# Moving basis combinations and one preparation to an earlier place in a four-part graph network kernel on one core

## The chip, the core and the metric

The kernel runs on one core of one Trainium2 chip. A core has TensorE (PE, matmuls and transposes; its weight loads are listed as PEld), VectorE (DVE), ScalarE (ACT), GpSimd (POOL) and SyncE (SP, which issues DMAs here), and 16 DMA engines. The engines run their own instruction lists and wait for each other on semaphores. The metric is the device time of one execution in microseconds (us), as the median of several runs.

## The reference, cut to what matters

Four graph networks follow each other on 625 nodes of 512 features and 10,000 edges. `x`, `src` and `dst` are given, `dst` sorted. Each part takes the normed and rectified `x` and adds its result to `x`.

```python
h = relu(layernorm(x));  x = x + L0(h)     # edge attention, then a feed-forward net
h = relu(layernorm(x));  x = x + L1(h)     # continuous filters per edge
h = relu(layernorm(x));  x = x + L2(h)     # 3 layers of directed mean aggregation
h = relu(layernorm(x));  x = x + L3(h)     # 2 relational layers with 30 bases

# L0, heads of 64:
qkv = layer_norm(node) @ Wqkv + bqkv
a = einsum(q[src], k[dst]) + dist_attn + path_attn        # a logit per edge and head
e = exp(a - segment_max(a, dst)[dst]);  sa = e / segment_sum(e, dst)[dst]
agg = segment_sum(v[src] * sa, dst);  x = agg @ Wo + bo;  ...feed-forward, + b2

# L2, each of 3 layers (W_self has three 512x512 parts ws, sf, sb):
h = relu(h @ ws.T + (mean_in(h) @ W_fwd.T) @ sf.T + (mean_out(h) @ W_bwd.T) @ sb.T)

# L3, each of 2 layers:
w = einsum('rb,bio->rio', att, basis)                     # 2 relations from 30 bases
x' = sum over edges of sigmoid(x_j @ gate[r]) * x_j @ w[r] + x @ root + bias
```

What depends on weights alone is computed in the kernel too, and beside the rest: the 15 "preparations" of L2's weights and the combinations of L3's bases.

## The kernel before, in words

Nodes are tiled as 5 chunks of 128, edges as 84 tiles of 128. Every engine has one list of instructions, written out by hand in program order, and the order in each list is the whole schedule: an engine stands still at a wait, with everything behind it. What the change touches stands in the first quarter of the program.

**Sort.** The edges are put in places by chunk of destination. TensorE makes name tables for 20 groups (`sort_names`, L1775, 8 matmul records a group) in two slots of PSUM, and DVE reads each group (`inner_ranks`, L1175, 4 instructions a group, 8 records with the reading of the sums). Group g may be made when group g-2 has been read: `pe.wait_ge(s_names_used, g - 1)`. After each 4 groups DVE computes 16 columns of places (`places`, L1234 to L1240). POOL scatters the edges' rows with 80 indirect DMAs (L727), each batch of 16 once its places are there.

**Projections.** Between the sort's steps TensorE does the projections of q and k. Its list there is: names of groups 4 to 7, transposes of the normed input, lookup 2, names of groups 8 to 11, `project(0)` (L1878, q), lookup 3, names of 12 to 15, `project(1)` (L1878, k), lookup 4, names of 16 to 19, and then `dense` (L1897): all pairs' logits, 20 products, which ACT and DVE copy out (L902, L1304) and SP stores as 10 blocks of 1,280 KB (`pair_d`, L593). Then comes v (L1905), 5 chunks in two slots of PSUM. DVE adds its bias (L1314), and chunk m is made when chunk m-2 has been added.

**Preparations.** `EARLY` lists 15, in this order: sf0 ws0 cf0 sb0 ws1 cb0 sf1 ws2 cf1 sb1 cb1 sf2 cf2 sb2 cb2. Those with s or w are 16 transposes (L1822), those with c are 16 products of 128x512 (L1820, two records each). A c product needs the s before it copied out by ACT (L869). Each reads 1,024 KB; SP issues the first three loads once v is made, and ACT issues the load of n+3 when it has copied n out. In PSUM each takes half of the banks. `ASKING = 14` of them stand ahead of the logits' transposes on TensorE. The 15th, cb2, is cut in three pieces (`prepare_last`, L1804), which stand between the steps of the logits' maximum.

**Combinations.** `combine_run` sums L3's 30 bases of the second layer, lower half, with two factors each: DVE does two instructions of 128x1024 a base (L1335, L1341) into `acc_run`, from three buffers `bas_run`, which SP fills (L583, 512 KB each) as they come free. All of it stands on DVE behind the v additions and the edges' ids (L1319 to L1326), and ahead of the logits (L1356).

**Logits and messages.** POOL gathers the logits of the edges (L740, 84 DMAs) and then the rows of v (L749, a ring of 21). DVE scales the logits, TensorE transposes them (L1921), DVE scans for the maxima of segments (L1363 to L1377), TensorE turns the ends of the scans (L1928), DVE joins them (L1383 to L1404), TensorE turns the carries (L1933), DVE scans again, TensorE transposes back (L1938), ACT takes exponentials (L916, L917), and the loop of messages begins (L1956, L1976 on TensorE, L1424 on DVE).

**Last part.** In L3 every matrix is split into a rounded upper and a rest, and `three` (L2160) sums three fast products. The bias of the first of L3's layers goes in as a product of one row in full f32 ahead of each chunk's sums (L2185, `rows` row 0); the second's is added to `xs` by one POOL instruction (L804), while the first of the two layers runs. The rests are made by DVE (`rest_of_side`, L1652).

## Time and profile before

| what | value |
|---|---|
| runs of before | 1354.73, 1359.07, 1360.41 us, median 1359.07 |
| profiled execution | 1360.03 us, of which the span of the trace is 1358.3 |
| busy, share of the span | PE 86%, PEld 61%, DVE 63%, ACT 32%, POOL 31% |
| chain that ended last, by engine | PE 57%, DVE 17%, DMA 11%, ACT 5% |
| moved by DMA | 187.82 MB, mean 138 GB/s |

Stages of the span, read from the busy time of each engine in each stretch:

| stretch, us | what runs | PE busy | DVE busy | DMA share |
|---|---|---|---|---|
| 46 to 106 | sort, q and k | 54.70 | 24.51 | 0.12 |
| 106 to 147 | all pairs | 28.22 | 31.88 | 0.75 |
| 147 to 167 | v | 19.84 | 8.03 | 0.54 |
| 167 to 303 | preparations, combinations | 95.48 | 75.75 | 0.98 |
| 303 to 337 | logits, cb2 | 21.88 | 24.03 | 0.47 |
| 337 to 468 | messages | 114.21 | 89.18 | 0.52 |
| 885 to 1358 | L2 and L3 | most of it | | |

A share of the whole span says little here, because the stages have different limits. What a change in one stage is worth is read from that stage: what each engine waited for, and which wait ended last.

### The profile page before, as it was taken

The page shows a single profiled execution, that of the slowest core. Times are in us where ns is not written, and L with a number is a line of the kernel's source. Part 1 is how long each engine was busy: PE and PEld are TensorE (multiplying, and loading weights), DVE is VectorE, ACT ScalarE, POOL GpSimd, SP SyncE. Part 2 cuts the span into 40 slices and gives each one's busy share as a digit, 9 for nine tenths or more (in the row PEclk, how much of TensorE's full clock was granted, in tenths as well). Part 3 has the DMA queues.
Part 4 walks back from the last instruction along what each step waited for, and adds up shares of the span by engine and source line. Part 5 has one row for each costly group of instructions (what it writes and reads, how often), then busy time and mean ns, then how long its engine had stood idle before and what let it go on. Part 6 is the DMA issues. An engine that isn't in the chain of part 4 may idle for free.

```text
span 1358.3 us, 15202 instructions
## 1 busy us (share of the span) xinstructions
PE 1174.0 (86%) x5421; PEld 822.1 (61%) x5440; DVE 862.2 (63%) x1405; ACT 436.0 (32%) x618; POOL 424.6 (31%) x405
## 2 busy tenths in 40 slices
PE   5597768847997799999897998899799998989996
PEld 4364344423543477544457997568587886778884
DVE  7618425767775649786569996636869697482211
ACT  2315121212111722100328995543232324233320
POOL 3878677772774001110037771000000000010000
PEclk8799888977999899999978999999799999899898
DMA  6215799994764024531124112034545554222001
GB/s 213 54 12 193 232 383 344 332 341 172 244 180 123 31 78 128 193 99 63 49 48 147 43 44 97 1 112 165 184 147 208 176 195 172 102 84 102 0 0 38
DMA packets 74337, 187.82 MB, mean 138 GB/s; under 512 B 14423, under 2 KB 17468, under 8 KB 69029
## 3 DMA queue, kind: packets, MB, share of 16 engines
q1 hardware_dynamic: 45044, 100.34, 21.3%
q0 software_dynamic: 21600, 64.66, 15.8%
q10 hardware_dynamic: 7632, 22.02, 4.4%
q8 instruction: 38, 0.62, 0.2%
q14 instruction: 23, 0.18, 0.0%
HBM read 149.93 MB, written 36.97 MB: 138 GB/s over the span
## 4 chain that ended last, share of the span: by engine, by line
PE 57%; DVE 17%; DMA 11%; ACT 5%; issue 5%; POOL 2%; SPq 2%; ACTq 0%; DVEq 0%; PEldq 0%
PE ps L2160 25%; DMA work<-in_L_gnn_basis 7%; PE ps L2065 5%; PE ps L2123 4%; PE ps L2055 4%; PE ps L1976 3%; DVE aux L1676 3%; PE ps L1878 3%; DVE work L1341 2%; POOL aux L749 2%; PE ps L2035 2%; DMA pair_d<-aux 2%; PE ps L1851 2%; DMA xs<-in_x 2%; PE ps L2108 2%
## 5 line engine op out<-in xcount | busy, mean ns | idle before, releaser
L2160 PE MATMUL ps<-work_r,hT_r 128*128 128x512 f32 x600 | 195.9, 408 | 2.1 <-DVE att_r L1648 1.4
L2160 PEld LDWEIGHTS ps<-work_r,hT_r 128*128 128x128 f32 x600 | 114.9, 194 | 32.9 <-issue 4.7
L2160 PE MATMUL ps<-work_r,att_r 128*128 128x512 f32 x300 | 121.2, 404 | 0.0
L727 POOL DMA_INDIRECT etab_d<-aux,edge x80 | 99.2, 1241 | 49.2 <-issue 49.2
L1652 DVE TENSOR_TENSOR bT_r<-bT,fT_r 128x512 fp32r<-128x512 f32 x50 | 38.7, 774 | 106.7 <-ACT fT_r L1065 106.7
L1676 DVE SCALAR_TENSOR_TENSOR aux<-aux,attb 128x1024 f32<-128x1024 f32 x84 | 103.1, 1278 | 2.4 <-DMA aux<-in_L_gnn_basis 2.4
L1341 DVE SCALAR_TENSOR_TENSOR work<-work,attb 128x1024 f32<-128x1024 f32 x58 | 72.0, 1296 | 42.1 <-DMA work<-in_L_gnn_basis 42.1
L2160 PE MATMUL ps<-fT_r,wA_r 128*128 128x512 f32 x250 | 87.0, 416 | 10.8 <-DVE bT_r L1652 10.8
L740 POOL DMA_INDIRECT lg<-pair_d,reli x84 | 86.2, 1026 | 29.1 <-issue 25.3
L1976 PE MATMUL ps<-work,hT_r 128*128 128x512 f32 x168 | 85.5, 642 | 8.8 <-DVE work L1424 6.5
L1820 PE MATMUL ps<-wA 128*128 128x512 f32 x160 | 77.3, 646 | 16.0 <-DMA wA<-in_L_gnn_W_bwd 6.2
L1494 DVE TENSOR_SCALAR work<-iota,srcf,flag 128x640 bf16<-128x640 f16 x168 | 64.3, 447 | 37.8 <-PE ps L2036 37.6
L2160 PE MATMUL ps<-fT_r,aux_r 128*128 128x512 f32 x250 | 80.7, 400 | 3.6 <-DVE bT_r L1652 3.6
L2123 PE MATMUL ps<-work_r 128*128 128x256 f32 x280 | 70.3, 288 | 10.3 <-DVE wA_r L1582 10.3
L749 POOL DMA_INDIRECT aux<-v_d,srcx x64 | 70.4, 1100 | 19.5 <-issue 18.6
L2065 PE MATMUL ps<-wA,aux 128*128 128x512 f32 x160 | 73.1, 599 | 1.3 <-issue 1.3
L2123 PE MATMUL ps<-wA_r,work_r 128*128 128x256 f32 x280 | 69.3, 288 | 0.0
L782 POOL DMA_DIRECT2D work<-early_d x9 | 5.4, 602 | 200.3 <-PE ps L2160 134.4
L1820 PEld LDWEIGHTS ps<-wA 128*128 128x128 f32 x160 | 32.6, 207 | 57.7 <-issue 46.3
L2160 PEld LDWEIGHTS ps<-work_r,att_r 128*128 128x128 f32 x300 | 58.1, 194 | 14.4
L2160 PEld LDWEIGHTS ps<-fT_r,wA_r 128*128 128x128 f32 x250 | 49.4, 197 | 26.1 <-DVE bT_r L1652 12.7
L778 POOL DMA_INDIRECT fT<-u_d,dstx x36 | 40.6, 1127 | 77.4 <-DMA u_d<-bT 66.7
(396 smaller groups left out, 2646.0 us busy)
## 6 DMA issues: line engine op xcount, KB each, us to landing
aux<-in_L_gnn_basis SPq DMA_DIRECT2D x44, 512.0 KB, 3.9
work<-in_L_gnn_basis SPq DMA_DIRECT2D x30, 512.0 KB, 9.5
fT<-in_L_gnn_basis POOLq DMA_DIRECT2D x24, 512.0 KB, 4.4
wA<-in_L_gnn_basis SPq DMA_DIRECT2D x22, 512.0 KB, 3.9
work<-early_d POOLq DMA_DIRECT2D x9, 1024.0 KB, 5.9
wA<-in_L_gnn_W_self ACTq DMA_DIRECT2D x7, 1024.0 KB, 14.9
pair_d<-aux SPq DMA_DIRECT2D x5, 1280.0 KB, 14.0
early_d<-work ACTq DMA_DIRECT2D x5, 1024.0 KB, 16.9
```

The costliest lines, as they stand in the source:

```text
L727: pool.indirect_dma_start(out=etab_d, out_offset=bass.IndirectOffsetOnAxis(ap=row[:, t:t + 1], axis=0), in_=etab[:, t, :], in_offset=None) ...
L740: pool.indirect_dma_start(out=lg[:, t, :], out_offset=None, in_=pair_d, in_offset=bass.IndirectOffsetOnAxis(ap=reli[:, t:t + 1], axis=0)). ...
L749: pool.indirect_dma_start(out=ring[t % RING], out_offset=None, in_=v_d, in_offset=bass.IndirectOffsetOnAxis(ap=srcx[:, t:t + 1], axis=0)). ...
L1341: ins = dve.scalar_tensor_tensor(acc_run[:, r], bas_run[b % 3], factor, acc_run[:, r], ALU.mult, ALU.add)
L1494: last = dve.tensor_scalar(hotS[:, 4 * k + j, :], iota16[:, :], srcf[:, at], flag[:, r, at], ALU.is_equal, ALU.mult)
L1676: ins = dve.scalar_tensor_tensor(acc[:, r], bas[u], factor, acc[:, r], ALU.mult, ALU.add)
L1820: last = pe.matmul(to[:, k], w[:, o, k * P:(k + 1) * P], early_s[:, o, :], start=o == 0, stop=o == K4 - 1)
L1976: pe.matmul(ps[:, bass.ds(c * 512, D)], one, msg[:, j, :], start=False, stop=False, skip_group_check=True)\
L2055: last = pe.matmul(o, w, h[:, k, nodes], start=k == i == 0, stop=(k, i) == (K4 - 1, 2))
L2065: last = pe.matmul(plan.slot(ps, "ffn2", m), node(g1T, j, m), w2s[:, j, :], start=j == 0, stop=j == 15)
L2123: last = pe.matmul(ps[:, 512 * m:512 * m + NF], hotL[k][:, j, m * P:(m + 1) * P], part[:, 4 * k + j, :], start=False, stop=False)
L2160: last = pe.matmul(o, lhsT, rhs, start=start and n == 0, stop=stop and n == 2)
```

## The change

It has three parts.

1. **Combinations.** Of the 30 bases, 0 to 5 are now combined behind `places(1)` and 6 to 11 behind `places(2)`, in DVE's list. Bases 12 to 15 stand one each behind the first four additions of v, and 16 to 29 where all stood. SP's loads of 0 to 11 stand ahead of its stores of pairs, those of 12 to 16 between these stores and the first loads for the preparations, and the rest behind the load of `Wo`. `acc_run` and the first buffers lie elsewhere in `work`, and so do the logits' scratch rows.
2. **Preparations.** `ASKING` is 15: cb2 is an ordinary preparation ahead of the logits' transposes, and `prepare_last` is gone.
3. **Biases.** Both of L3's biases are split by DVE into a rounded upper and a rest, two rows of `rows_r`, while the first layer of L2 runs. They go in as one product of two rows in the fast format ahead of each chunk's sums, in both of L3's layers (L2185's place). POOL's addition (L804) and DVE's wait for it are gone.

The core of the diff:

```diff
-ASKING = 14
+ASKING = 15
+AHEAD_RUN = 12
@@ SP: loads @@
+            load_run(range(AHEAD_RUN))
             for n in range(2 * NC):
                 ...
+            sp.wait_ge(s_place, 5)
+            load_run(range(AHEAD_RUN, AHEAD_RUN + 5))
             sp.wait_ge(s_pre_job, pre.number("v", NC - 1))
             ...
-            sp.wait_ge(s_place, 5)
-            load_run(range(3))
             sp.wait_ge(s_v_out, 16)
             ...
-            load_run(range(3, NBASE))
+            load_run(range(AHEAD_RUN + 5, NBASE))
@@ POOL @@
-                if l == LAYERS - 1:
-                    pool.wait_ge(s_norm, seen(5))
-                    pool.wait_ge(s_l3par, 6 * 16)
-                    pool.tensor_tensor(xs[:, :, :], xs[:, :, :], rows[:, 1, :]..., ALU.add).then_inc(s_added, 1)
@@ DVE: sort @@
             inner_ranks(range(4, 8))
             places(1)
+            dve.wait_ge(s_attb, 32)
+            combine_run(range(6))
             inner_ranks(range(8, 12))
             places(2)
+            combine_run(range(6, AHEAD_RUN))
             inner_ranks(range(12, 16))
@@ DVE: v @@
                 dve.tensor_tensor(vf[:, m, :], pre.slot(ps, "v", m)[:, 0:D], bv, ALU.add).then_inc(s_pre_dve, 1)
+                if m < NC - 1:
+                    combine_run([AHEAD_RUN + m])
@@ DVE: where all stood @@
-            combine_run()
+            combine_run(range(AHEAD_RUN + NC - 1, NBASE))
@@ DVE: first layer of L2 @@
+                    step(dve.tensor_copy(ones_r, ones[0:2, :]))
+                    for j in range(2):
+                        step(dve.tensor_copy(bias_upper, rows[0:2, j, :]))
+                        step(dve.tensor_tensor(rows_r[0:2, j, :], rows[0:2, j, :], bias_upper, ALU.subtract))
+                        step(dve.tensor_copy(rows_r[0:1, j, :], bias_upper[0:1]))
@@ PE: own @@
-                if l == 3:
-                    pe.wait_ge(s_l3par, 6 * 16)
-                    pe.matmul(o, ones[0:1, :], rows[0:1, 0, :], start=True, stop=False)
+                if l >= 3:
+                    pe.matmul(o, ones_r, rows_r[0:2, l - 3, :], start=True, stop=False)
```

VectorE's list in the sort, from the reading of the groups 4 to 7 to that of the groups 12 to 15, first before (L1175 is `inner_ranks`, L1234 and L1240 open and close `places`):

```order
L1175 SCALAR_TENSOR_TENSOR ps,edge<-ps,edge,earlier 125x125 x16
L1234 TENSOR_TENSOR work<-ps,work 125x512
...
L1240 SCALAR_TENSOR_TENSOR edge<-edge 125x16
L1175 SCALAR_TENSOR_TENSOR ps,edge<-ps,edge,earlier 125x125 x16
L1234 TENSOR_TENSOR work<-ps,work 125x512
...
L1240 SCALAR_TENSOR_TENSOR edge<-edge 125x16
L1175 SCALAR_TENSOR_TENSOR ps,edge<-ps,edge,earlier 125x125 x16
```

and the same stretch of the changed kernel, whose line numbers are its own (L1173 is `inner_ranks`, L1281 and L1287 `combine_run`):

```order
L1173 SCALAR_TENSOR_TENSOR ps,edge<-ps,edge,earlier 125x125 x16
L1232 TENSOR_TENSOR work<-ps,work 125x512
...
L1238 SCALAR_TENSOR_TENSOR edge<-edge 125x16
L1281 TENSOR_SCALAR work<-work,attb 128x1024 x2
L1287 SCALAR_TENSOR_TENSOR work<-work,attb 128x1024 x10
L1173 SCALAR_TENSOR_TENSOR ps,edge<-ps,edge,earlier 125x125 x16
L1232 TENSOR_TENSOR work<-ps,work 125x512
...
L1238 SCALAR_TENSOR_TENSOR edge<-edge 125x16
L1287 SCALAR_TENSOR_TENSOR work<-work,attb 128x1024 x12
L1173 SCALAR_TENSOR_TENSOR ps,edge<-ps,edge,earlier 125x125 x16
```

Twelve instructions of combining now stand ahead of the reading of the groups 8 to 11, and twelve ahead of that of the groups 12 to 15.

TensorE's list from the last preparations to the start of the messages, before (L1822 and L1820 prepare, L1804 is cb2, L1921 to L1938 are the logits' transposes):

```order
L1822 MATMUL ps<-ident,wA 128x128 x16
L1921 MATMUL ps<-ident,work 112x128 x12
L1804 MATMUL ps<-wA 128x512 x8
L1928 MATMUL ps<-ident,ends 1x112 x5
L1804 MATMUL ps<-wA 128x512 x4
L1933 MATMUL ps<-ident,work 112x1 x2
L1804 MATMUL ps<-wA 128x512 x4
L1938 MATMUL ps<-ident,work 128x112 x6
```

and now:

```order
L1820 MATMUL ps<-ident,wA 128x128 x16
L1818 MATMUL ps<-wA 128x512 x16
L1919 MATMUL ps<-ident,work 112x128 x12
L1924 MATMUL ps<-ident,ends 1x112 x5
L1928 MATMUL ps<-ident,work 112x1 x2
L1932 MATMUL ps<-ident,work 128x112 x6
```

The 16 products of cb2 stand in one piece ahead of the logits' transposes, which follow each other with nothing between.

VectorE's list at the additions of v (L1331) in the changed kernel, where one row of five additions stood before:

```order
L1331 TENSOR_TENSOR aux<-ps,wA 128x512
L1287 SCALAR_TENSOR_TENSOR work<-work,attb 128x1024 x2
L1331 TENSOR_TENSOR aux<-ps,wA 128x512
L1287 SCALAR_TENSOR_TENSOR work<-work,attb 128x1024 x2
L1331 TENSOR_TENSOR aux<-ps,wA 128x512
```

A base is combined behind each of the first four additions.

## Rows read from the trace of the kernel before

**Rows 1.** Windows, all engines; columns: stretch, length, busy (count), PEclk, DMA share, GB/s.

```profile
167.00:303.00 136.00, 95.48 (x304) 50.50 (x304) 75.75 (x79) 26.17 (x14) 102.38 (x101) 0.86 0.98 349
```

**Rows 2.** The chain that ended last, in order of time: start, length, what.

```profile
291.39 10.86 DMA work<-in_L_gnn_basis
```

**Rows 3.** Timeline of PE, sort and projections: start, length, what [idle before <-releaser].

```profile
49.48 3.72 PE L1775 MATMUL ps<-ident,edge 125*125 125x125 f32 x16 [15.49 <-DVE ps L1175]
...
59.78 2.21 PE L1775 MATMUL ps<-ident,edge 125*125 125x125 f32 x16 [0.44 <-DVE ps L1175]
61.83 17.47 PE L1878 MATMUL ps<-hT,wA 128*128 128x512 f32 x64
```

**Rows 4.** Timeline of DVE in the sort.

```profile
56.66 0.18 DVE L1240 SCALAR_TENSOR_TENSOR edge<-edge 125x16 int32<-125x16 int32 x1
58.51 0.36 DVE L1175 SCALAR_TENSOR_TENSOR ps<-ps,edge,earlier 125x125 f32<-125x125 f32 x1 [1.67 <-PE ps L1775]
...
81.08 0.35 DVE L1175 SCALAR_TENSOR_TENSOR ps<-ps,edge,earlier 125x125 f32<-125x125 f32 x1 [15.49 <-PE ps L1775]
```

**Rows 5.** Timeline of DVE, the additions of v and the first combinations.

```profile
156.58 0.69 DVE L1314 TENSOR_TENSOR aux<-ps,wA 128x512 f32<-128x512 f32 x1 [2.67 <-PE ps L1905]
...
189.34 1.41 DVE L1335 TENSOR_SCALAR work<-work,attb 128x1024 f32<-128x1024 f32 x2 [11.06 <-DMA work<-in_L_gnn_basis]
192.02 2.48 DVE L1341 SCALAR_TENSOR_TENSOR work<-work,attb 128x1024 f32<-128x1024 f32 x2 [1.26 <-DMA work<-in_L_gnn_basis]
```

**Rows 6.** Windows, all engines, end of the stores of pairs.

```profile
157.00:162.00 5.00, 5.00 (x13) 2.13 (x13) 0.96 (x2) 0.00 (x0) 0.28 (x1) 1.00 0.19 57
```

**Rows 7.** DMAs that touch the bases' tensor, 160 to 310 us.

```profile
DMA to landing us min/median/max: 3.5/9.5/19.2
```

**Rows 8.** Timeline of PE, the preparations.

```profile
175.72 5.56 PE L1822 MATMUL ps<-ident,wA 128*128 128x128 f32 x32 [8.88 <-DMA wA<-in_L_gnn_W_self]
...
205.70 16.27 PE L1820 MATMUL ps<-wA 128*128 128x512 f32 x32 [6.18 <-DMA wA<-in_L_gnn_W_bwd]
...
230.32 2.51 PE L1820 MATMUL ps<-wA 128*128 128x512 f32 x3 [4.29 <-DMA wA<-in_L_gnn_W_fwd]
...
250.39 15.67 PE L1820 MATMUL ps<-wA 128*128 128x512 f32 x32 [2.63 <-ACT wA L869]
...
286.00 1.91 PE L1822 MATMUL ps<-ident,wA 128*128 128x128 f32 x16
306.90 2.81 PE L1921 MATMUL ps<-ident,work 128*112 128x128 f32 x12 [18.98 <-DVE work L1359]
```

**Rows 9.** The chain that ended last, logits to messages, and its end.

```profile
310.61 9.85 PE ps L1804 x16
...
328.91 1.89 ACT work L869
...
336.40 1.98 PE ps L1956 x5
...
1262.92 82.83 PE ps L2160 x366
```

**Rows 10.** Timeline of POOL, its first gather of v.

```profile
283.63 0.95 POOL L749 DMA_INDIRECT fT<-v_d,srcx  x1 [0.30 <-issue]
```

**Rows 11.** Timelines of PE, POOL and DVE in L3's first layer.

```profile
1152.65 1.12 PE L2185 MATMUL ps<-rows,ones 1*128 1x512 f32 x2
...
1201.11 5.66 POOL L804 TENSOR_TENSOR xs<-xs,rows 128x2560 f32<-128x2560 f32 x1 [26.15 <-PE ps L2160]
...
1202.36 4.96 DVE L1652 TENSOR_TENSOR bT_r<-bT,fT_r 128x512 fp32r<-128x512 f32 x1 [1.75 <-ACT fT_r L1065]
...
1207.37 0.79 PE L2160 MATMUL ps<-fT_r,aux_r 128*128 128x512 f32 x1 [3.56 <-DVE bT_r L1652]
```

**Rows 12.** Timelines of DVE in L2's first layer and of ACT in L3's first.

```profile
917.99 0.69 DVE L1652 TENSOR_TENSOR bT_r<-bT,fT_r 128x512 fp32r<-128x512 f32 x1 [2.12 <-ACT fT_r L1065]
...
1155.72 0.81 ACT L839 ACTIVATE hn<-xs,nmr,rstd 128x512 f32<-128x512 f32 x1 [2.16 <-DVE nmr L1274]
```

77 lines of the change are left out of this document (32 added, 45 removed).

## The prediction

> **What bounds the kernel now.** I read the stages first, then the chain of waits, then the timelines of the engines at the places that the change touches. In the stage of the preparations and combinations the DMA engines are busy 98% of 136 us and TensorE 95 us of them [rows 1]. The chain of waits goes there from one load of a basis to the next, the last ones at 291 us [rows 2]. TensorE had finished 14 preparations at 287.9 and then stood still for 18.98 us, until VectorE had combined the last basis and scaled the logits [rows 8]. So VectorE, fed by the DMA engines, ends this stage, and TensorE's own list is 19 us ahead of it. That is the reserve the change can use, and no more: behind it TensorE's list is the next limit, and it becomes longer by the 15th preparation.
>
> Now the place to which the work goes. In the sort VectorE is idle twice for about 15.5 us, while TensorE projects q and k. The first pause ends at 81.08 [rows 4] and begins behind the places of the groups 8 to 11. The first six bases, however, don't stand there. They stand one step earlier, behind the places of the groups 4 to 7, which end at 56.84 [rows 4]. Behind them VectorE reads the groups 8 to 11, from 58.51 [rows 4], and TensorE waits for that: it makes group 10 only when group 8 has been read, and the projection of q, 61.83 in the trace, stands behind the groups 10 and 11 [rows 3].
>
> **Combinations, the front.** A basis costs VectorE 2.48 us for its two instructions, the first 1.41 [rows 5]. Six cost 1.41 + 5 x 2.5 = 13.9 us. From 56.84 on they end at 70.8, and the reading of group 8 begins there and not at 58.51. That is 12.3 us later, and everything behind it in TensorE's list goes with it, since the trace shows TensorE with work from 59.78 to the end of the projection [rows 3]. The loads don't hold this up further: three buffers are filled long before 56.84, and a load has about 5 us (two bases) to land, where the quickest landed in 3.5 [rows 7].
>
> Before TensorE restarts it has stood still for about 12 us. After the pause of 15.49 us at 49.48 its 16 name products took 3.72 us, where 16 otherwise take 2.21 with a wait of 0.44 in them [rows 3]; that is the lower of the two levels of the clock, 1.2 against 2.4 GHz. I take 1.5 us for it. Lower end: 0. Upper end: 4, if the projection starts at the lower level too. The next six bases, 15.0 us, begin behind the places of the groups 8 to 11 and end at about the time when TensorE, itself 13.8 us late, has finished q and one name group. They fit in the pause, as the change's title says, and cost nothing more; their cover is the projection's 17.47 us [rows 3], and each microsecond over it would be paid by TensorE. Sum of the front: 12.3 + 1.5 = 13.8 us late, with 12.3 and 17 as bounds. The stage of all pairs and the one of v follow in the same list and keep this.
>
> **Combinations, at v.** Bases 12 to 15 stand between the additions of v. TensorE needs addition m-2 for chunk m, and VectorE would need 0.69 + 2.48 us for each of them, under the 3.4 between two additions (0.69 and 2.67 of waiting) [rows 5]. So with the bases in place it costs 0. But SP issues their loads behind the last store of pairs, and the DMA engines are done with these stores only shortly before 157 [rows 6], 10 us after that issue. If the loads land behind the stores, basis 12 is there at about 158.5 in the old times, where VectorE stands from 153.9 on. Followed through the two slots, the last chunk of v is then made 1.7 us later. If all three loads land together, at 161, it is 4. I take 2.2, from 0 to 5. The trace has both kinds of landing, 3.5 and up to 19.2 us [rows 7]. The Trainium skill (DMA: Bandwidth & Descriptors, Queues, rings and completion order) says that descriptors of one ring are consumed in ring order on each DMA engine; by that the loads start behind SP's stores, which would make it at least the 1.7 and never 0.
>
> Queued behind the waits for these loads are SP's first loads for the preparations and the edges' ids on VectorE, for which POOL waits with its 84 gathers of logits. These ended at 283.63 [rows 10] and end at about 299 now, still under TensorE's list.
>
> **Preparations.** TensorE starts them when the first load is there, 8.88 us after v [rows 8]. With a little less in the queues I take 0.5 off. So they start 13.8 + 2.2 - 0.5 = 15.5 us later, at 191.2. The 14 old ones took from 175.72 to 287.91, 112.2 us [rows 8]. Two of their waits were for DMA, 6.18 and 4.29 us [rows 8]. Sixteen fewer bases lie in this stage, 8.4 MB of the 47 that 349 GB/s moved in 136 us [rows 1]. But the 14 left are loaded in its first half, behind v's store and Wo, and both waits stand there. I take 2 us off. Bounds: 0, and 12 if both waits go with the slow restart behind them (16.27 and 15.67 a product with a pause ahead). So 14 end at 287.9 + 15.5 - 2 = 301.4.
>
> The 15th follows: 2.63 us for the copy of sb2, 15.67 for the product [rows 8], and 1.88 for ACT's copy out plus 0.4 [rows 9], in all 20.6 us. The logits' transposes begin at 322.0, where they began at 306.90. VectorE has long finished its 14 bases then. The bound has moved from VectorE's combinations to TensorE's list.
>
> Between the transposes and the messages it was 29.5 us, 306.90 to 336.40 [rows 8, 9]. Now nothing stands between their steps. The first piece of cb2, 9.85 us from 310.61 [rows 9], held the ends' transposes 2.6 us; ACT's copy of cb2, 1.89 us in front of the exponentials [rows 9], held them 0.9; and the transposes ran at the lower clock after 18.98 us of rest, 1.3 us. That is 4.8 less, 24.7. The messages begin at 346.7 and not at 336.4: **10.3 us later**. Their loop keeps that, since the ring of v is refilled only as messages are made.
>
> **Biases.** POOL's addition took 5.66 us from 1201.11 and beside it VectorE's subtraction took 4.96 and not 0.69; TensorE waited for it 3.56 us [rows 11], and restarted at the lower clock, about 1.5 more. All of it goes: -5.1 (bounds -3.6 and -5.5). The full-precision bias products took 1.05 us each from start to start, five of them; the fast one takes 82.83/366 = 0.23 [rows 9], ten of them. In one of the five chunks the next transpose waits for a norm that ACT ends at 1156.53 [rows 12], so four count: -4 x 0.82 + 5 x 0.23 = -2.1 (bounds 0 and -3). VectorE's seven small instructions in L2's first layer, none over 0.7 us, about 3.3 in all, lie ahead of five subtractions with idle time of 2.12 us before each [rows 12]: 0, or 3 if TensorE is close behind. Sum of the last part: -7.2.
>
> **Sum.** 10.3 - 7.2 = +3.1 us on the profiled execution's 1360.03, so 1363.1. It lay 1.0 above the median of the runs, so I say **1362 us** against 1359.07, which is within the 0.5% (6.8 us) that a measurement of this kernel can tell from no change.
>
> **The rivals.** (A) The forecast: front 13.8 late, TensorE's list the new bound, last part 7 us shorter: 1362. Chance 0.52, its own range 1356 to 1368.
> (B) The preparations are relieved as meant: without the bases both DMA waits and the restarts behind them go (12 instead of 2), v costs nothing. That gives 1362 - 10 - 2 = 1350. For it speaks the 98% of the DMA engines [rows 1]; against it that both waits fall where bases are still loaded. Chance 0.14.
> (C) Slower. The stall at v is decided by the landing of bases 12 and 13. Behind stores of 1,280 KB it can take the 19.2 us of rows 7; each base then holds an addition and so a slot of PSUM, and the first loads of the preparations wait too: from about 6 us on at v, with 17 in the front, it is 1362 + 3 + 5 = 1370, and up to 1374 with nothing gained at the two waits. Chance 0.27.
> (D) The front isn't late, because the six bases are combined beside something that TensorE waits for anyway. It would need TensorE to have the names of groups 10 and 11 without VectorE, which its wait forbids. Then 1362 - 14 = 1348. Chance 0.04. The rest, 0.03, is more than 1374.
>
> **Range and chances.** 1354 to 1371 leaves out most of B, D and the end of C. Faster by over 0.5% is under 1352.3: B in two thirds and D, 0.13. Slower by over 0.5% is over 1365.9: C and the upper part of A, 0.32. Within: 0.55.
>
> **What the changed profile would show.** VectorE's twelve combining instructions from 56.8 to 70.8, a wait of TensorE of about 12 us ahead of name group 10, the projection of q at about 75.6 (if it is at 62, D holds). The all pairs stage 14 us later. The last chunk of v 16 us later (20 or more: C). The DMA share of the preparations' stage under 0.9, and TensorE with no wait of 19 us ahead of the logits' transposes, which begin at about 322 (312 or less: B). The messages at 347. No long subtraction beside POOL in L3, and the stretch from the messages to the end 7 us shorter. The forecast is wrong if the transposes begin before 315 or after 328.

## The result

The changed kernel takes **1367.74 us** (median; 1365.74 to 1371.02), the kernel before in the same comparison 1357.22 us (1350.60 to 1360.41). The ratio is 1.0089, with a 95% interval of 1.0061 to 1.0117. A second comparison of the same two, beside later experiments, gave 1367.52 against 1354.29 us, ratio 1.011 (1.008 to 1.014). Every ratio here is estimated from the runs of a comparison, with its interval, and isn't the quotient of the two medians (that would be 1.0078 and 1.0098). The change makes the kernel slower by about 1%.

The forecast was 1362, from 1354 to 1371. The time lies in the range, 5.7 us above the point. The likeliest case, "within 0.5%", was not what happened: both intervals lie wholly above 1.005.

In the profiled executions the two stand closer, 1365.74 against 1360.03 us. That of before was at the slow end of its runs, and that of after was the fastest of its own. This matters below.

From the page of the profile of the changed kernel: the span, the busy times, the 40 slices, the chain's shares, and three groups (line, engine, operation, what it writes and reads, count, then busy us, mean ns of one, idle us before and what ended it).

```profile
span 1364.0 us, 15205 instructions
...
PE 1172.9 (86%) x5421; PEld 824.5 (60%) x5440; DVE 860.0 (63%) x1412; ACT 436.2 (32%) x618; POOL 420.6 (31%) x404
...
PE   4288778884897789999997999899799998999996
...
PEclk8788878997899979999978999999799998999898
DMA  6532989948565014452124111205635556323001
...
PE 60%; DVE 17%; DMA 7%; issue 6%; ACT 6%; POOL 2%; SPq 1%; ACTq 0%; DVEq 0%; PEldq 0%
...
L1818 PE MATMUL ps<-wA 128*128 128x512 f32 x192 | 88.4, 620 | 14.9 <-ACT wA L869 7.9
...
L1654 DVE TENSOR_TENSOR bT_r<-bT,fT_r 128x512 fp32r<-128x512 f32 x50 | 34.1, 688 | 96.8 <-ACT fT_r L1063 96.7
...
L2154 PE MATMUL ps<-fT_r,aux_r 128*128 128x512 f32 x250 | 79.3, 395 | 0.0
```

TensorE's share of the chain rose from 57 to 60% and the DMAs' fell from 11 to 7%: the first step of the forecast, that TensorE's list takes over from VectorE and its loads, can be seen already here. The subtraction of the split (L1654, L1652 before) takes 688 ns in the mean, not 774, and TensorE's wait for it at `fT_r,aux_r`, 3.6 us before, is 0.0.

The sort and the front of the changed kernel, timelines of DVE and then of PE (start, length, what, [idle before <-releaser]). L1281 and L1287 combine, L1173 reads a group, L1782 makes names, L1876 projects q. They answer to [rows 3, 4].

```profile
57.16 0.18 DVE L1238 SCALAR_TENSOR_TENSOR edge<-edge 125x16 int32<-125x16 int32 x1
57.25 1.41 DVE L1281 TENSOR_SCALAR work<-work,attb 128x1024 f32<-128x1024 f32 x2
58.58 12.05 DVE L1287 SCALAR_TENSOR_TENSOR work<-work,attb 128x1024 f32<-128x1024 f32 x10
70.53 0.35 DVE L1173 SCALAR_TENSOR_TENSOR ps<-ps,edge,earlier 125x125 f32<-125x125 f32 x1
```

```profile
71.81 3.72 PE L1782 MATMUL ps<-ident,edge 125*125 125x125 f32 x16 [11.42 <-DVE ps L1173]
75.33 17.54 PE L1876 MATMUL ps<-hT,wA 128*128 128x512 f32 x64
```

Here is the first half of the story in six rows: 13.5 us of combining between the places and the next group, a wait of TensorE of 11.42 us for that group, names at the lower clock level (3.72 us), and q at 75.33 instead of 61.83.

The same kernel at v (L1903), in the preparations (L1818, L1820) and up to the messages (L1950), timeline of PE; below it the load of basis 12 in the chain, and DVE's first step on the logits. They answer to [rows 5, 8, 9].

```profile
161.50 13.57 PE L1903 MATMUL ps<-wA,hT 128*128 128x512 f32 x24 [3.69 <-ACT aux L902]
179.13 9.87 PE L1903 MATMUL ps<-wA,hT 128*128 128x512 f32 x16 [4.05 <-DVE aux L1331]
194.29 5.65 PE L1820 MATMUL ps<-ident,wA 128*128 128x128 f32 x32 [5.29 <-DMA wA<-in_L_gnn_W_self]
...
302.51 13.97 PE L1818 MATMUL ps<-wA 128*128 128x512 f32 x32 [2.63 <-ACT wA L869]
318.60 1.49 PE L1919 MATMUL ps<-ident,work 128*112 128x128 f32 x12 [2.12 <-ACT work L869]
...
344.72 1.49 PE L1950 MATMUL ps<-work 128*128 128x512 bf16 x3 [4.82 <-issue]
```

```profile
161.69 14.28 DMA work<-in_L_gnn_basis
```

```profile
301.43 0.86 DVE L1358 SCALAR_TENSOR_TENSOR lg<-lg,att 128x672 f32<-128x672 f32 x1 [36.84 <-DMA lg<-pair_d,reli]
```

The same step in the trace of before:

```profile
305.02 0.86 DVE L1356 SCALAR_TENSOR_TENSOR lg<-lg,att 128x672 f32<-128x672 f32 x1
```

The logits were ready for VectorE at 301.43, 3.6 us earlier than in the profile before. TensorE took them up at 318.60, 11.7 us later than before, because the fifteenth preparation ran from 302.51 to 316.48, and its copy followed, 2.12 us. This is the place to keep in mind.

### The profile page after: what moved, and what is told of

Read it like the earlier page. It is cut to its first block, busy times and chain, and to the rows that moved or that the text cites. A ratio compares the mean times of both kernels' runs of the same rounds, so it can differ in the third digit from the quotient of the medians.

```text
span 1364.0 us, 15205 instructions
## 1 busy us (share of the span) xinstructions
PE 1172.9 (86%) x5421; PEld 824.5 (60%) x5440; DVE 860.0 (63%) x1412; ACT 436.2 (32%) x618; POOL 420.6 (31%) x404
## 4 chain that ended last, share of the span: by engine, by line
PE 60%; DVE 17%; DMA 7%; issue 6%; ACT 6%; POOL 2%; SPq 1%; ACTq 0%; DVEq 0%; PEldq 0%
PE ps L2154 22%; PE ps L1818 6%; PE ps L2059 5%; PE ps L2117 4%; PE ps L2049 4%; DVE aux L1678 4%; PE ps L1970 3%; PE ps L1876 3%; POOL aux L753 2%; PE ps L2029 2%; DMA pair_d<-aux 2%; PE ps L1849 2%; PE ps L2102 2%; DMA xs<-in_x 1%; DMA wA<-in_L_gnn_W_fwd 1%
## 5 line engine op out<-in xcount | busy, mean ns | idle before, releaser
L731 POOL DMA_INDIRECT etab_d<-aux,edge x80 | 104.3, 1304 | 51.4 <-issue 50.2
L1818 PE MATMUL ps<-wA 128*128 128x512 f32 x192 | 88.4, 620 | 14.9 <-ACT wA L869 7.9
L1287 DVE SCALAR_TENSOR_TENSOR work<-work,attb 128x1024 f32<-128x1024 f32 x58 | 71.1, 1287 | 43.3 <-DMA work<-in_L_gnn_basis 43.2
L2154 PE MATMUL ps<-fT_r,wA_r 128*128 128x512 f32 x250 | 88.4, 423 | 10.3 <-DVE bT_r L1654 10.3
L1654 DVE TENSOR_TENSOR bT_r<-bT,fT_r 128x512 fp32r<-128x512 f32 x50 | 34.1, 688 | 96.8 <-ACT fT_r L1063 96.7
L744 POOL DMA_INDIRECT lg<-pair_d,reli x84 | 83.0, 988 | 37.0 <-issue 25.3
L1818 PEld LDWEIGHTS ps<-wA 128*128 128x128 f32 x192 | 37.6, 199 | 62.1 <-issue 54.4
## 6 DMA issues: line engine op xcount, KB each, us to landing
wA<-in_L_gnn_W_self ACTq DMA_DIRECT2D x7, 1024.0 KB, 10.5
early_d<-work ACTq DMA_DIRECT2D x5, 1024.0 KB, 13.5
```

The source lines that it names most:

```text
L731: pool.indirect_dma_start(out=etab_d, out_offset=bass.IndirectOffsetOnAxis(ap=row[:, t:t + 1], axis=0), in_=etab[:, t, :], in_offset=None) ...
L744: pool.indirect_dma_start(out=lg[:, t, :], out_offset=None, in_=pair_d, in_offset=bass.IndirectOffsetOnAxis(ap=reli[:, t:t + 1], axis=0)). ...
L1287: ins = dve.scalar_tensor_tensor(acc_run[:, r], bas_run[b], factor, acc_run[:, r], ALU.mult, ALU.add)
L1818: last = pe.matmul(to[:, k], w[:, o, k * P:(k + 1) * P], early_s[:, o, :], start=o == 0, stop=o == K4 - 1)
L2154: last = pe.matmul(o, lhsT, rhs, start=start and n == 0, stop=stop and n == 2)
```

## The experiments

Twelve kernels in three comparisons, each against the kernel before. The first (e) ran on one chip, the other two (f, g) on another. In the expectations P and K name theories, and the other letters their rivals. "Messages" is the start of TensorE's first message product, 336.40 in the trace of before. "14 preparations" is the end of the fourteenth on TensorE, 287.91 before.

**1. The two groups of six one step later (e1).** The changed kernel, with both groups of bases moved into the pauses of 15.5 us that VectorE has anyway.

```diff
-            dve.wait_ge(s_attb, 32)
-            combine_run(range(6))
             inner_ranks(range(8, 12))
             places(2)
-            combine_run(range(6, AHEAD_RUN))
+            dve.wait_ge(s_attb, 32)
+            combine_run(range(6))
             inner_ranks(range(12, 16))
             places(3)
+            combine_run(range(6, AHEAD_RUN))
```

> The changed kernel with the two groups of six bases one step later each: 0 to 5 behind the places of the groups 8 to 11, and 6 to 11 behind the places of the groups 12 to 15, where the trace of before has its two pauses of 15.5 us. Theory P (place in the list): the whole front delay comes from the reading of the groups 8 to 11 that stands behind the first six bases. Then the projection of q begins at 61 to 63 us again, the all pairs stage at about 111 and not at 124.7, and the kernel is 13 to 14 us faster than the changed one, 0.990 to 0.995 of before. Rival R (load): combining on VectorE and 12 loads beside the projections slow TensorE or the sort wherever they stand. Then the all pairs stage still begins after 118, and the time is over 1.000 of before.

Measured: 1352.43 us, ratio 0.9972 (0.9946 to 0.9998). Its timeline of PE, q and the last chunks of v:

```profile
61.87 2.31 PE L1876 MATMUL ps<-hT,wA 128*128 128x512 f32 x5
...
166.06 6.20 PE L1903 MATMUL ps<-wA,hT 128*128 128x512 f32 x10 [6.29 <-DVE aux L1331]
```

q is back at 61.87: twelve bases in real pauses cost TensorE nothing there. The wait at v, 6.29 us, stays. So front and v are two separate losses, and the order of two calls is worth over 1% (0.9972 against 1.0089). P has the mechanism, but its ratio missed: 0.9972 lies above the 0.990 to 0.995 expected. The distance to the changed kernel, 1.2% or about 16 us, is somewhat over the 13 to 14 us that P named. The messages begin at 335.57, only 9.2 us earlier.

**2. No bases at v (e2).** The changed kernel with bases 12 to 29 combined where all stood before, and their loads there too.

```diff
-                if m < NC - 1:
-                    combine_run([AHEAD_RUN + m])
...
-            combine_run(range(AHEAD_RUN + NC - 1, NBASE))
+            combine_run(range(AHEAD_RUN, NBASE))
```

> The changed kernel without the bases 12 to 15 between the additions of v: they are combined with the others behind the ids, and their loads stand behind the store of v. The first twelve stay where the changed kernel has them. Theory P: v takes 20.2 us again from its first product to the end and not 27.5, and TensorE's first preparation comes 7 us earlier, less up to 3.6 because the first load then waits for more of the stores of pairs and other loads. VectorE has 4 bases more but is not the bound. 3 to 7 us faster than the changed kernel, 1.002 to 1.007 of before. Rival S: the 7 us at v are given back in the preparations, since the four bases are loaded there again, and the time stays at 1.007 to 1.010.

Measured: 1355.47 us, ratio 1.001 (0.9983 to 1.0036). v takes 19.1 us (159.68 to 178.8) where it took 27.5 in the changed kernel and 20.2 before; messages at 339.44, 5.3 us earlier than in the changed kernel. So the bases at v cost TensorE 8.4 us there, of which 5.3 reach the messages. S falls. The kernel is 0.8% faster than the changed one, about 11 us, more than the 3 to 7 that P expected. In the two traces the rest lies behind the messages, where the programs are the same: 4.1 us up to the edges' attributes and 4.0 in L3, both of them TensorE's clock (last section), against 1.9 the other way between. How much of the medians' difference is due to that is not shown.

**3. The biases alone (e3).** The kernel before with part 3 of the change and nothing else.

```diff
-                if l == 3:
-                    pe.wait_ge(s_l3par, 6 * 16)
-                    pe.matmul(o, ones[0:1, :], rows[0:1, 0, :], start=True, stop=False)
+                if l >= 3:
+                    pe.matmul(o, ones_r, rows_r[0:2, l - 3, :], start=True, stop=False)
```

> The kernel before with the third part of the change alone: both of L3's biases as rounded rows in TensorE's sums, no addition on POOL. Theory P: the subtraction beside POOL's addition takes 0.69 us and not 4.96, TensorE does not wait 3.56 us there and does not restart at the lower clock, and the bias products take 0.23 us each; 5 to 8 us faster than before, 0.994 to 0.996. Rival T: the small instructions on VectorE in L2 or a wait for the norm take the gain back: within 2 us of before.

Measured: 1350.70 us against 1355.39, ratio 0.9956 (0.9931 to 0.9980). By the ratio that is 6 us, with 2.7 and 9.4 as its ends, as P expected. L3 is the stretch in which it acts: the subtraction that [rows 11] shows beside POOL's addition, and TensorE's group of products that waited for it, now from e3's timeline of DVE and its page of the profile.

```profile
1193.49 0.69 DVE L1650 TENSOR_TENSOR bT_r<-bT,fT_r 128x512 fp32r<-128x512 f32 x1 [1.51 <-ACT fT_r L1063]
```

```profile
L2163 PE MATMUL ps<-fT_r,aux_r 128*128 128x512 f32 x250 | 79.6, 396 | 0.0
```

POOL's addition is gone, the subtraction takes 0.69 us and not 4.96, and TensorE's idle time ahead of that group is 0.0 and not 3.6 us.

This experiment showed something else that I had not looked for. Its code is that of before until L2, and yet its messages begin at 330.06 and not at 336.40. Its timeline of DVE, last basis and first step on the logits, and of PE:

```profile
295.90 2.59 DVE L1339 SCALAR_TENSOR_TENSOR work<-work,attb 128x1024 f32<-128x1024 f32 x2 [2.40 <-DMA work<-in_L_gnn_basis]
298.63 0.86 DVE L1354 SCALAR_TENSOR_TENSOR lg<-lg,att 128x672 f32<-128x672 f32 x1
```

```profile
300.50 2.81 PE L1924 MATMUL ps<-ident,work 128*112 128x128 f32 x12 [12.30 <-DVE work L1357]
```

The bases were all combined 6.4 us earlier than in the profiled execution of before (298.63 against 305.02 on the logits, and TensorE waited 12.30 and not 18.98 us [rows 8]). The one execution on which the forecast rested had them late. A third trace with the old order of the combinations, that of the next experiment, has 297.48 where its fourteen preparations ended at 285.60: about 14 us of reserve, by the 2.0 us from logits to transposes. So the reserve that the change could use was nearer to 12 or 14 than to 19 us.

**4. Fifteen preparations ahead, alone (e4).** The kernel before with cb2 as an ordinary preparation ahead of the logits' transposes.

```diff
-ASKING = 14
+ASKING = 15
...
-            prepare_last((0, 1))
...
-            prepare_last((2,))
...
-            prepare_last((3,)).then_inc(s_early_job, 1)
```

> The kernel before with the second part of the change alone: all 15 preparations ahead of the logits, the 30 combinations where they stood. Theory P: the 15th product fills TensorE's rest of 19 us, the logits' transposes begin at 307 to 310 us, and the way from them to the messages is 25 and not 29.5 us: 1 to 4 us faster than before, 0.997 to 0.999. Rival U: the load and store of the 15th take bandwidth from the last bases, the combinations end later and the gain is gone or the time rises by up to 2 us.

Measured: 1358.33 us, ratio 1.0001 (0.9978 to 1.0024). Timeline of PE:

```profile
288.23 15.67 PE L1818 MATMUL ps<-wA 128*128 128x512 f32 x32 [2.63 <-ACT wA L869]
306.02 2.35 PE L1919 MATMUL ps<-ident,work 128*112 128x128 f32 x10 [2.12 <-ACT work L869]
333.39 1.91 PE L1950 MATMUL ps<-work 128*128 128x512 bf16 x4 [4.82 <-issue]
```

Against the trace of before its messages are 3.0 us earlier, against that of e3, whose list is the old one too, 3.3 us later. The comparison by many runs says: nothing that can be measured, neither P's gain nor U's loss, as long as most of cb2 lies under TensorE's old wait.

**5. The changed kernel again (f1)**, unchanged, beside the next three on one chip.

> The changed kernel as it is, to stand beside the other three on one chip. The theory of the front (P: the first twelve combinations stand ahead of the reading of group 8 on VectorE and push TensorE back by 13 us; v's stall adds 7 us; the preparations give back 3 to 6, the last biases 5 to 9) expects what it measured before: 1.006 to 1.012 of the kernel before, near 1366. The rival (R: the difference is made of clock luck in single runs) expects the ratio to fall within 0.995 to 1.005 this time.

Measured: 1367.52 us (1361.36 to 1371.58), ratio 1.011 (1.008 to 1.014). q at 75.01, messages at 346.91. The rival, that single runs made the difference, falls.

**6. Real pauses and no bases at v (f2).** The edits of 1 and 2 together.

```diff
-            dve.wait_ge(s_attb, 32)
-            combine_run(range(6))
             inner_ranks(range(8, 12))
             places(2)
-            combine_run(range(6, AHEAD_RUN))
+            dve.wait_ge(s_attb, 32)
+            combine_run(range(6))
             inner_ranks(range(12, 16))
             places(3)
+            combine_run(range(6, AHEAD_RUN))
...
-                if m < NC - 1:
-                    combine_run([AHEAD_RUN + m])
```

> The changed kernel with both of its new combination groups corrected: bases 0 to 11 one step later on VectorE, in real pauses, and none at v (12 to 29 behind the reciprocals as before the change). P expects q at 61.9, v from 146 to 165.5 (19 to 20 us, not 27), the first preparation near 171, messages 4 to 7 us ahead of the run that had the true pauses with v's bases (335.6), so 329 to 332, and a time of 0.992 to 0.996 of before. R (v's stall is covered by the wait for the first weight) expects the messages at 335 and a ratio of 0.997 again.

Measured: 1345.97 us, ratio 0.9938 (0.9917 to 0.9959); v 19.0 us, first preparation at 172.34, messages at 330.95. All as theory P had it.

**7. Real pauses, bases at v loaded early (f3).** The edit of 1 and this one, with the buffers to match.

```diff
-            load_run(range(AHEAD_RUN))
+            load_run(range(AHEAD_RUN + 3))
...
-            load_run(range(AHEAD_RUN, AHEAD_RUN + 5))
+            load_run(range(AHEAD_RUN + 3, AHEAD_RUN + 5))
```

> Real pauses, and the four bases stay at v, but the loads of 12 to 14 are issued ahead of the stores of all pairs, into buffers of the front. P: v's stall was the load of basis 12 behind the stores (14.3 us from issue to landing), so it goes: v in 20 to 22 us, first preparation at 171 to 173, messages 329 to 333, ratio 0.991 to 0.996. The rival S: it is the four combinations themselves (8 passes of 1.3 us, 10 us of VectorE between v's bias additions) that TensorE waits for, and v stays at 25 to 28 us, ratio 0.996 to 0.998 as with the pauses alone.

Measured: 1353.55 us, ratio 0.9990 (0.9963 to 1.0017). Timeline of PE and of DVE:

```profile
146.76 17.40 PE L1903 MATMUL ps<-wA,hT 128*128 128x512 f32 x40 [1.84 <-ACT aux L902]
...
311.96 1.32 PE L1919 MATMUL ps<-ident,work 128*112 128x128 f32 x5 [15.92 <-DVE work L1361]
```

```profile
190.55 0.18 DVE L1338 CAST srcx<-att 128x28 int32<-128x28 f32 x1 [24.28 <-DMA att<-etab_d]
...
310.08 0.86 DVE L1358 SCALAR_TENSOR_TENSOR lg<-lg,att 128x672 f32<-128x672 f32 x1 [64.14 <-DMA lg<-pair_d,reli]
```

On v the expectation is met: with the four combinations in place and their loads early, v takes 17.4 us, so S falls, and what TensorE waited for was the load behind the stores. On the time it missed, and TensorE stood still for 15.92 us ahead of the transposes. The loss is in another chain: the ids of the edges. They come from a table that POOL scatters into DRAM and reads back, VectorE turns them into ids (L1338), and POOL then gathers 84 times for the logits. VectorE got the table at 190.55, and the logits were there at 310.08.

Part of it is the read of the table. DMA issues between 150 and 200 us, this kernel and then experiment 12, columns: what, queue, count, KB each, median us to landing:

```profile
att<-etab_d POOLq DMA_DIRECT2D x3, 504.0 KB, 10.4
```

```profile
att<-etab_d POOLq DMA_DIRECT2D x3, 504.0 KB, 4.7
```

In f3 SP's weight loads of 1,024 KB are issued from 164.2 on, and the read of the table at 181.0 comes behind them. In the other kernel they are issued at 175.7, behind the read at 174.2. The Trainium skill (DMA: Bandwidth & Descriptors, Queues, rings and completion order) says that a DMA engine takes turns between the queues that have work for it; the two rows agree with that: the read on POOL's queue is slower beside SP's loads, though it isn't behind them in a queue.

But f2 has a slow read too (8.7 us), and its logits were there at 298.74. Of the 11.3 us between the two, 1.7 are the read. Another 4.9 come earlier, since f3's last scatter is issued at 174.11 against 169.22, and 6.1 at the end, where 9.2 us pass from the issue of the last gather (300.88) to the logits, against 3.1. What lies between gives 1.4 back. In f4, whose code is the same up to there, both of these are as in f2 (169.57 and 3.1). They belong to this execution. The traces thus explain only about 2 us of the 0.5% by which f3's median is above f2's (0.9990, 0.9938); the rest is open.

**8. As 7, with cb2 in pieces again (f4).**

> As the one with early loads, but the fifteenth preparation is again cut in pieces between the logits' transposes. P: ahead of the transposes it costs 18 us and saves the waits beside which the pieces stood, net 3 us in its favour (the kernel before with that part alone had its messages 3.0 us earlier), so this run has its messages 1 to 5 us later than the one with 15 ahead, ratio 0.001 to 0.003 higher. The rival T: the logits (ready near 301) are no bound once the front is on time, and the pieces win: messages 2 to 6 us earlier.

Its diff against 7 is that of experiment 9. Measured: 1349.72 us, ratio 0.9969 (0.9944 to 0.9995); logits at 297.83, transposes at 299.90, messages at 328.04, where f3, with the fifteenth ahead, had 338.98. T had the direction and P had not, but the pair doesn't settle the price of the pieces. The intervals of f3 and f4 overlap, and in the traces f3 is late because of its logits (310.08): TensorE had been done with cb2 and waited. The nearest trace whose logits are like f4's is f2, with 330.95. What the pair suggested is that the part of the change that looked harmless alone isn't so once TensorE has no wait to put it under. That led to the last four, which test it.

**9. The changed kernel with the fifteenth preparation in pieces (g1).** Parts 1 and 3 of the change stay.

```diff
-ASKING = 15
+ASKING = 14
...
+            prepare_last((0, 1))
             pe.wait_ge(s_ends, 1)
...
+            prepare_last((2,))
...
+            prepare_last((3,)).then_inc(s_early_job, 1)
```

> The changed kernel with one part undone: the fifteenth preparation is again cut in pieces between the logits' transposes. Theory K: in the changed kernel the logits are ready at 301 to 303 and the fourteen preparations end at 300, so the fifteenth stands bare on the path (18 us ahead of the transposes, of which the pieces would cost 5 between them); expected: transposes at 303 to 306, messages at 331 to 335 in place of 344.7 and 346.9, ratio 0.999 to 1.004. The rival N, the sum of single prices as measured alone (that part took 3 us off the kernel before): messages near 350, ratio 1.012 to 1.015.

Measured: 1348.87 us (1344.76 to 1353.69), ratio **0.9956** (0.9936 to 0.9977). Timeline of PE:

```profile
299.35 1.91 PE L1831 MATMUL ps<-ident,wA 128*128 128x128 f32 x16
303.93 2.32 PE L1930 MATMUL ps<-ident,work 128*112 128x128 f32 x12 [2.67 <-DVE work L1363]
...
331.86 1.44 PE L1965 MATMUL ps<-work 128*128 128x512 bf16 x3 [5.21 <-issue]
```

q is still 13 us late and v still waits 5.70 us, and yet the messages begin at 331.86, within 2 us of e3 with the old front. The time is e3's too (0.9956 both). With the pieces back, the late front and the stall at v cost nothing against e3, where VectorE's long list was the bound. They aren't free: g4 (experiment 12) differs from this kernel by the place of the twelve bases alone, and is 1.0% faster, with its messages 11.2 us earlier. K is confirmed, and the gain is larger than it said.

**10. The late front alone (g2).** The kernel before, with the first twelve bases exactly where the change has them.

```diff
+            dve.wait_ge(s_attb, 32)
+            combine_run(range(6))
             inner_ranks(range(8, 12))
             places(2)
+            combine_run(range(6, AHEAD_RUN))
...
-            combine_run()
+            combine_run(range(AHEAD_RUN, NBASE))
```

> The kernel before with one part of the change alone: the first twelve combinations where the changed kernel has them, six of them ahead of the reading of group 8; none at v, the fifteenth preparation in pieces, the old biases. N: TensorE is 13 us late at q and stays so, ratio 1.008 to 1.012. K: before the change it was VectorE that ended last ahead of the logits (its combinations ended at 304.9, the logits' first step ran at 305.0, 23 us after their last gather was issued); with twelve combinations gone from there the logits go by their gathers, near 292 to 301, and TensorE, late by 13, ends its fourteen preparations at 293 to 297; so transposes at 295 to 303, messages 324 to 332 against 336.4, ratio 0.991 to 0.998, although q is 13 us late.

Measured: 1348.01 us, ratio 0.9952 (0.9933 to 0.9971). Timelines of PE and of DVE:

```profile
296.40 2.54 PE L1925 MATMUL ps<-ident,work 128*112 128x128 f32 x12 [3.92 <-DVE work L1363]
...
324.36 1.86 PE L1960 MATMUL ps<-work 128*128 128x512 bf16 x4 [5.21 <-issue]
```

```profile
267.57 2.48 DVE L1291 SCALAR_TENSOR_TENSOR work<-work,attb 128x1024 f32<-128x1024 f32 x2 [0.47 <-DMA work<-in_L_gnn_basis]
294.33 0.86 DVE L1360 SCALAR_TENSOR_TENSOR lg<-lg,att 128x672 f32<-128x672 f32 x1 [24.28 <-DMA lg<-pair_d,reli]
```

q starts at 74.99, 13 us late, and the kernel is faster, as K said; N falls. Its fourteen preparations end at 292.48, VectorE is done with the bases at 270.05 and waits 24.28 us for the last gather of logits. Before, TensorE's fourteen ended at 287.91 and VectorE's bases at 304.9, with the gathers' last issue at about 282; now it is 292.48, 270.05 and, with its landing, 294.33.

**11. All corrected, no bases at v (g3):** f2 with the pieces. **12. The same with bases 12 to 15 at v (g4):** e1 with the pieces, so the changed kernel with two corrections.

> Twelve combinations in real pauses, none at v, the fifteenth preparation in pieces, the last biases in TensorE's sums. K: fourteen preparations end near 284, the logits are ready at 292 to 299 and are the bound; transposes at 294 to 300, messages at 322 to 328 against 331.0 with the fifteenth ahead; ratio 0.988 to 0.993 where that one had 0.994. N: the fifteenth in pieces costs its 3 us: ratio 0.996.

> As the one before it, but with bases 12 to 15 at v, loaded behind the stores of all pairs as in the change. Only v's stall (7 us of TensorE) sets it apart. K: TensorE has 10 us to spare ahead of the logits, so the stall is covered, and the time is that of its neighbour within 0.3%. N: the stall shows, 5 to 7 us more than the neighbour.

Measured: g3 1342.43 us, ratio 0.9903 (0.9879 to 0.9928), messages at 327.63. g4 **1336.03 us** (1334.34 to 1337.59), ratio **0.9857** (0.9831 to 0.9884), messages at 320.69. Timelines of g4: PE, then POOL.

```profile
288.09 1.91 PE L1831 MATMUL ps<-ident,wA 128*128 128x128 f32 x16
292.68 2.42 PE L1930 MATMUL ps<-ident,work 128*112 128x128 f32 x12 [2.67 <-DVE work L1363]
...
320.69 1.86 PE L1965 MATMUL ps<-work 128*128 128x512 bf16 x4 [5.24 <-issue]
```

```profile
174.17 1.71 POOL L737 DMA_DIRECT2D att<-etab_d  x3 [1.97 <-DMA etab_d<-aux,edge]
179.58 1.02 POOL L744 DMA_INDIRECT lg<-pair_d,reli  x1 [3.70 <-DVE reli L1342]
```

g3 came as K expected. g4 came as neither: not equal, and not slower, but 0.46% faster, with intervals that just overlap (0.9879 to 0.9884). Every run of g4 (1334.34 to 1337.59) lies below every run of g3 (1339.39 to 1345.29). TensorE had no 10 us to spare, only 0.6, because the logits came earlier too. f4 and g4 differ by the early loads alone, f4 has no stall at v, and it is the slower by 1.1% (0.9969, 0.9857). A part of that can be read from the traces. Here is f4's read of the table, its first gather and its first step on the logits:

```profile
175.93 1.71 POOL L737 DMA_DIRECT2D att<-etab_d  x3 [5.17 <-DMA etab_d<-aux,edge]
185.27 1.02 POOL L744 DMA_INDIRECT lg<-pair_d,reli  x1 [7.63 <-DVE reli L1342]
```

```profile
297.83 0.86 DVE L1360 SCALAR_TENSOR_TENSOR lg<-lg,att 128x672 f32<-128x672 f32 x1 [49.40 <-DMA lg<-pair_d,reli]
```

g4 stalls at v (8.31 us, first preparation at 183.56 against 173.33), and so SP's weight loads are issued at 175.7, after the read of the edges' table at 174.17; in f4 they are issued at 168.0, before it. POOL then waits 5.17 us for its last scatter and not 1.97, and the read takes 9.2 us and not 4.7. The gathers start at 185.27 against 179.58, the logits are ready at 297.83 against 290.59, and g4's fourteen preparations, late as they are, end at 290.0. That makes 7.4 us at the messages, and 7.2 between the two profiled executions. The medians differ by 13.7 us: f4's runs lie in two groups, five from 1342 to 1346 and seven from 1349 to 1355, and its trace is one of the first group. What parts the groups is open. The stall at v does by accident what a later issue of the weight loads would do on purpose; that kernel I have not run, so this last reading rests on traces. g4 is faster than both kernels of the case.

## Why the time came out so

The fourteen traces, in us. "Logits" is the start of VectorE's first step on them.

| kernel | cb2 | 14 preparations end | logits | transposes | messages | ratio |
|---|---|---|---|---|---|---|
| before | pieces | 287.91 | 305.02 | 306.90 | 336.40 | 1 |
| e3 biases only | pieces | 288.21 | 298.63 | 300.50 | 330.06 | 0.9956 |
| g2 front only | pieces | 292.48 | 294.33 | 296.40 | 324.36 | 0.9952 |
| g1 changed, pieces | pieces | 301.26 | 301.82 | 303.93 | 331.86 | 0.9956 |
| f4 early v, pieces | pieces | 280.45 | 297.83 | 299.90 | 328.04 | 0.9969 |
| g3 | pieces | 286.03 | 296.25 | 298.31 | 327.63 | 0.9903 |
| g4 | pieces | 290.00 | 290.59 | 292.68 | 320.69 | 0.9857 |
| e4 15th only | ahead | 285.60 | 297.48 | 306.02 | 333.39 | 1.0001 |
| changed | ahead | 299.88 | 301.43 | 318.60 | 344.72 | 1.0089 |
| changed again, f1 | ahead | 299.54 | 302.70 | 319.95 | 346.91 | 1.0110 |
| e1 | ahead | 288.29 | 290.62 | 308.70 | 335.57 | 0.9972 |
| e2 | ahead | 292.18 | 294.11 | 312.60 | 339.44 | 1.0010 |
| f2 | ahead | 284.03 | 298.74 | 304.44 | 330.95 | 0.9938 |
| f3 | ahead | 277.74 | 310.08 | 311.96 | 338.98 | 0.9990 |

One rule gives the column of the transposes to 1 us, and with it the result. In pieces: logits + 2.0, in all seven, since the fourteen preparations were always done before the logits, in g1 and g4 by 0.6 us only. Ahead: the later of logits + 2.0 and the fourteen preparations + 18.7 to 20.5 (cb2 and its two copies; 13.97 or 15.67 by the clock). From the transposes to the messages it is then 27.9 to 29.6 us with the pieces between them and 26.1 to 27.4 without. Ahead thus saves 2 us and needs 18 us of wait to stand under. Before the change that wait was there, 19 us in the profiled execution, 12 and about 14 in two others. Part 1 of the change uses it up: it shortens VectorE's list and, by the late front and the stall at v, delays TensorE's. Either part does no harm alone: the front alone has 0.9952, the fifteenth ahead alone 1.0001, and parts 1 and 3 without part 2 (g1) have the 0.9956 of part 3 alone. Part 2 on top of them, which is the changed kernel, moves the messages from 331.86 to 344.72 and 346.91, and the ratio from 0.9956 to 1.0089 and 1.011. The same step with the front in the real pauses, from g4 to e1, moves the messages from 320.69 to 335.57 and the ratio from 0.9857 to 0.9972. These two pairs differ by nothing but the place of cb2 (e1 and g4 ran on different chips, each beside the kernel before).

**Point by point.**
- *What bounds*: right. TensorE's list took over from VectorE's, and its reserve was the thing to watch. But its size was read from one execution, 18.98 us, and e3 and e4 show 12 and about 14: the sum was made against a kernel that had its messages at 336.4, while two traces of the same list have 330 to 333.
- *Front, 13.8 us*: right. Measured 13.5 at q, and 13.5 at all pairs; lower clock for the names 3.72 us, as forecast. e1 confirms the mechanism. The second group cost nothing, as said. But v starts 14.9 us later (161.50 against 146.65): TensorE's wait there for ACT's copies is 3.69 and not 2.28 us, and the forecast had all pairs hand on the same delay.
- *v, 2.2 us (0 to 5)*: **the term that lay outside its bounds.** v took 27.5 us against 20.2, 7.3 more, outside the bounds. Basis 12 landed 14.28 us after its issue, at 175.97; in the old times that is 161.1, the upper bound's 161 and not the 158.5 that I took. TensorE's wait for it was 4.05 us, and the upper bound had 4. What no bound had is the clock: behind the wait sixteen products took 9.87 us, where in e2 forty took 19.1, so 7.6 for sixteen. That is 2.3 more, and the first 24 took 13.57 for 11.5. That the loads behind the stores are the cause was right; f3, with early loads, has v in 17.4 us. Case C put its threshold at 6 us, and that was passed. The forecast's own sign of C, the end of v 20 us later or more, was seen as well: 189.00 against 166.85, 22 us.
- *First load -0.5, preparations -2*: too little. The first load cost 5.29 and not 8.88 us of wait, -3.6, and the fourteen took 105.6 and not 112.2 us, -6.6. Case B's mechanism was there by half. Together they are 7.7 us better than forecast, where v and its late start are 6.2 us worse: the fourteen ended at 299.88, forecast 301.4. That this came so close is luck, not a right price for v.
- *15th, 20.6 us*: measured 18.7 (the product ran at the higher clock, 13.97); transposes at 318.60, forecast 322.0. *The way to the messages, -4.8*: measured 26.1 against 29.5, -3.4. *Messages +10.3*: measured +8.3 against the profile of before, but +14.7 against e3.
- *Biases, -7.2*: about right. From the turn at the start of L3 (1143.99 before) to TensorE's last product it is 201.4, 204.1 and 198.4 us in the three traces with the old biases, and 192.0 (eight traces) or 195.0 to 196.0 (three) with the new ones. In the profiled pair that is 201.4 to 196.0, -5.4; the means of the traces differ by 8.3, and by e3's comparison it is -6, from -2.7 to -9.4. The sign that the forecast named, 7 us less from the messages to the end, was not seen: in the profiled pair it is 2.6 less, since the 4.3 us of clock in the next point stand against it.
- *Sum, +3.1*: +5.7 in the profiled pair. It is made of 8.3 at the messages, 0.9 in their loop, 4.3 from there to the transposes of the edges' attributes (the clock, last section), -2.4 up to L3 (a stretch that takes 474.5 to 481.6 us in the fourteen traces, for a reason not looked for) and -5.4 in L3. The medians differ by 10.5, since the profile of before was 2.8 us above its median and that of after 2.0 below.

**The rivals.** A's own range, 1356 to 1368, holds the first median, 1367.74, by 0.3 us only, and its sum had two large errors of opposite sign. B fails at 318.60, with part of its relief real. C had the mechanism at v, and its sign was seen, but the front was 13.5 and not 17 us late and the preparations gave back more than the stall cost beyond the forecast. D fails at 75.33. The forecast named as its own test transposes between 315 and 328, and they began at 318.60. What it did not ask is what the parts do to each other. It priced the 15th preparation at its full 20.6 us, about rightly (18.7 and 20.4 in the two traces), but never set beside it the pieces' 2 us in the same situation, and so could not see that this one part decides the sign.

## What to carry to other kernels

Work moved into idle time costs nothing only as long as nobody else uses the same idle time: before adding the gains of several edits, list for each engine when its list ends at the next meeting point, and apply the edits to that list together. A filler that is cut in pieces between short dependent steps is the safe form, since it also fits when there is no long wait; the same filler in one piece needs the whole wait. Place a pause by who reads next, not by who is idle: the same twelve instructions one step earlier held TensorE for 13.5 us and one step later for none. When an engine will wait for a load that stands behind large stores in its queue, take the late landing for the price (14.28 us here), and add what the lower clock costs behind the wait (2.3 us here).

## What the runs showed of the hardware

**TensorE's clock makes two times of one stretch.** From the feed-forward's first product for the second half of the nodes (L2055, 470.19 in the trace of before) to the transposes of the edges' attributes (L2085, 662.38) no kernel here differs from another. From one execution to the next it varies all the same. In fourteen traces it lasted 192.2 to 192.7 us five times and 195.9 to 196.5 us nine times, never between. The changed kernel has both, one in each of its traces. A window of 8 us behind the start of that stretch, in the first trace and in f1 (columns as in [rows 1], the clock is the third number from the end):

```profile
485.00:493.00 8.00, 7.04 (x28) 5.79 (x28) 0.00 (x0) 1.05 (x2) 0.00 (x0) 0.57 0.00 0
```

```profile
485.00:493.00 8.00, 7.29 (x46) 5.97 (x46) 0.00 (x0) 1.30 (x3) 0.00 (x0) 1.00 0.01 2
```

Behind a rest of 2.89 us 28 products went through, mostly at 1.2 GHz (granted clock 0.57), and in f1 behind one of 3.17 us 46 at 2.4 GHz (1.00). The Trainium skill (TensorE: Matmul & The Clock Gate, The HAM clock gate) describes the lower level as the state from which activity releases the clock, and the traces agree: TensorE works on in both, and the granted clock is 0.50 from 480 to 488 us and 1.00 from 492 on in the first trace, 0.57 from 480 to 484 and 1.00 from there on in f1. What decides when it rises is not shown here. The difference is 4 us in this stretch, and 3 to 4 between the two groups of L3's times with the new biases. There too the granted clock differs: from 1140 to 1170 us and from 1170 to 1200 it is 0.83 and 0.83 in the first trace, 0.94 and 0.89 in f1. So about half a percent of this kernel can lie in the clock alone, and a single pair of profiles can't tell less than that.

**A small read beside large loads of another queue takes nearly twice as long.** The read of the edges' table is three DMAs of 504 KB on POOL's queue. In the six traces in which SP issued its weight loads of 1,024 KB ahead of it, its median was 8.3 to 10.4 us (e3, e4, f2, f3, f4, g3). In the trace of before, where they were issued 0.5 us behind it, it was 6.7. In the seven in which they were issued about 1.6 us or more behind it, it was 4.5 to 5.9 (the changed kernel, f1, e1, e2, g1, g2, g4). SP's store of v and loads of bases follow the weight loads closely, so the rows don't tell these apart.
